# Layer 3's attention in rows of 8 queries by 16 heads, with both score terms added in one PSUM bank

## What was changed

The 8 units of 128 queries by 4 heads become 16 units; each has two score tiles whose 128 rows are 8 queries by 16 heads. For the content scores DVE spreads each query over 16 columns, with the elements of the other heads zero (widen), so one f32 matmul of depth 128 takes a tile against all keys. The relative scores come from bf16 matmuls that handle two queries at once and accumulate in the same bank, in the orientation in which the softmax reads them; the copies to SBUF and the transposes of scores are gone. The relative values are computed unit by unit, since all heads of a query lie in one unit. The values are weighed once in 4 units. The split of the keys, their write to DRAM, and the reads of keys and queries for the bf16 content matmuls are gone; the split and the round trip of the queries for the relative scores stay. The output bias is added to the residual before the units, and all products of the output projection accumulate in one bank, read once at the end.

The core of the diff (the functions that go are shown above):

```diff
-        rel = arena[:, 0:4 * H * P].rearrange("p (t c h q) -> p t c h q", t=2, c=2, h=H)
-        qd = q_st[:, 0:4, :].rearrange("p c s -> p (c s)").bitcast(BF16).rearrange("p (t h q) -> p t h q", t=2, h=H)
+        UNITS3, TILE3 = 16, 8
...
+        turned3 = arena[:, 0:4 * H * P].rearrange("p (t c n) -> p t c n", t=2, c=2)
+        q_wide = arena[:, E1 * FF1 + 4 * N:].rearrange("p (u n) -> p u n", u=UNITS3)
+        qd_flat = mA[:, 27 * P:43 * P]
+        qd = qd_flat.bitcast(BF16).rearrange("p (t h q) -> p t h q", t=2, h=2 * H)
...
+        def score_bank(u):
+            return u % 2
...
+        def content3(pe, u):
+            if u >= 2:
+                until(pe, c3["exped"], u - 1)
+            pe.wait_ge(a3["wide"], u // 2 + 1)
+            for s in range(2):
+                nc.tensor.matmul(ps[:, score_bank(u), S * s:S * s + S], q_wide[:, u, tile(s)], keys3, start=(s == 0), stop=False,
+                                 skip_group_check=True)
+        def distances3(pe, u):
+            t = u // 8
+            pe.wait_ge(a3[f"spread{t}"], 16 * 2)
+            for s in range(2):
+                for j in range(4):
+                    pair = TILE3 * (u % 8) + 4 * s + j
+                    m = S - 1 - (P * t + pair)
+                    mm = nc.tensor.matmul(ps[32 * j:32 * j + 32, score_bank(u), S * s:S * s + S], qd[:, t, :, pair], relk[:, m:m + S],
+                                          start=False, stop=True, skip_group_check=True)
+            mm.then_inc(c3["scored"].sem, 1)
+        def turn3(pe, u):
+            until(pe, c3["normed"], u + 1)
+            until(pe, c3["pool_normed"], u + 1)
+            if u >= 2:
+                until(pe, c3[f"moved{u % 2}"], u // 2)
+            out_ = ps[:, turn_bank(u), :].rearrange("p (c s n) -> p c s n", c=2, s=2)
+            for c in range(2):
                 for s in range(2):
...
+                    mm = nc.tensor.transpose(out_[:, c, s, :], prob_rows(u)[:, s, tile(c)], ident[:, :])
+            mm.then_inc(c3["turned"].sem, 1)
+        def rel_values3(pe, u):
+            t = u // 8
+            until(pe, c3[f"moved{u % 2}"], u // 2 + 1)
+            for x in range(4):
                 for c in range(2):
...
+                    for e in range(2):
+                        for ab in range(2):
+                            g, pair, i = 2 * e + ab, TILE3 * (u % 8) + 2 * x + e, 4 * (u % 8) + x
+                            at_ = 2 * H * pair + H * ab
+                            mm = nc.tensor.matmul(ps[QG * g:QG * g + H, VALUE_BANKS[t], HD * i:HD * i + HD],
+                                                  turned3[:, t, c, at_:at_ + H], relv[:, c, P * t + QH * ab + pair, :],
+                                                  start=(c == 0), stop=(c == 1), skip_group_check=True)
+            if u % 8 == 7:
+                mm.then_inc(a3["rv"], 1)
+        def weigh3_pe(pe, k):
+            t, part_ = k // 2, k % 2
+            pairs = slice(QG * part_, QG * part_ + QG)
+            for w in range(4):
+                for c in range(2):
+                    by_head = turned3[:, t, c, :].rearrange("p (x ab h) -> p h ab x", ab=2, h=H)
+                    for j in range(4):
+                        h = 4 * w + j
+                        mm = nc.tensor.matmul(ps[32 * j:32 * j + HD, 6 + t, tile(w)].rearrange("p (ab x) -> p ab x", ab=2)[:, :, pairs],
+                                              v_all[:, c, h * HD:h * HD + HD], by_head[:, h, :, pairs], start=(c == 0), stop=(c == 1),
+                                              skip_group_check=True)
+            if part_:
+                mm.then_inc(c3["weighed"].sem, 1)
...
         def l3_attn_pool(pool):
...
+            pool.wait_ge(x_done, x_before(3))
+            nc.gpsimd.memset(qd_flat, 0.0).then_inc(a3["cleared"], 1)
             pool.wait_ge(a3["keys_sb"], 1)
-            split(pool, pool_link, nc.gpsimd.tensor_copy, nc.gpsimd.tensor_tensor, keys3, keys3_rest,
-                  [kparts[:, k, :] for k in range(3)], nothing).then_inc(a3["kdone"], 1)
...
+            for u in range(UNITS3):
+                until(pool, c3["inverted"], u + 1)
+                rows = prob_rows(u)[:, 1, :]
+                nc.gpsimd.tensor_scalar(rows, rows, rsum[:, u % 4, 1:2], None, ALU.mult).then_inc(c3["pool_normed"].sem, 1)
...
+            clear_outputs(pe)
+            pe.wait_ge(a3["keys_sb"], 1)
+            content3(pe, 0)
+            content3(pe, 1)
+            pe.wait_ge(a3["distances"], 1)
+            distances3(pe, 0)
             pe.wait_ge(a3["values_sb"], 1)
-            pe.wait_ge(a3["content"], 16 * 2)
-            pe.wait_ge(a3["k_landed"], 16 * 2)
-            stream_pe(pe, A3x)
-            rel_outputs_pe(pe)
+            for n in range(UNITS3 + 2):
+                if n + 1 < UNITS3:
+                    if n:
+                        content3(pe, n + 1)
+                    distances3(pe, n + 1)
+                if 1 <= n < UNITS3 + 1:
+                    turn3(pe, n - 1)
+                if 2 <= n:
+                    rel_values3(pe, n - 2)
+                    if (n - 2) % 4 == 3:
+                        weigh3_pe(pe, (n - 2) // 4)
+            rel_turn_pe(pe, 0)
+            out_project3(pe, 0)
+            rel_back_pe(pe, 0)
+            rel_turn_pe(pe, 1)
+            out_project3(pe, 1)
+            rel_back_pe(pe, 1)
+            pe.wait_ge(a3["rf"], 2)
+            nc.tensor.matmul(ps[:, 0, 0:S], w3x[:, 3, :], rf_sb, start=False, stop=True, skip_group_check=True).then_inc(a3["y"], 1)
...
-            rel_scores_move(v, nc.vector.tensor_copy, 0)
-            stream_dve(v, A3x)
-            rel_outputs_dve(v)
+            def widen(u0, u1):
+                t, x0, n = u0 // 8, TILE3 * (u0 % 8), TILE3 * (u1 - u0)
+                src = q[:, tile(t)].rearrange("p (ab x) -> p x ab", ab=2)[:, x0:x0 + n, :]
+                nc.vector.tensor_tensor(q_wide[:, u0:u1, :].rearrange("p u (x ab h) -> p (u x) ab h", ab=2, h=H),
+                                        src.unsqueeze(3).broadcast_to([P, n, 2, H]),
+                                        heads.unsqueeze(1).unsqueeze(1).broadcast_to([P, n, 2, H]), ALU.mult).then_inc(a3["wide"], 1)
...
+            for u in range(0, UNITS3, 2):
+                widen(u, u + 2)
...
+            def maxima(u):
+                until(v, c3["scored"], u + 1)
+                nc.vector.tensor_reduce(negmax3[:, u % 4, :], ps[:, score_bank(u), :].rearrange("p (s k) -> p s k", s=2), X, ALU.max,
+                                        negate=True).then_inc(c3["maxed"].sem, 1)
+            def normalise(u):
+                until(v, c3["exped"], u + 1)
+                nc.vector.reciprocal(rsum[:, u % 4, 0:2], sums[:, u % 4, 0:2]).then_inc(c3["inverted"].sem, 1)
+                until(v, c3["inverted"], u + 1)
+                rows = prob_rows(u)[:, 0, :]
+                nc.vector.tensor_scalar(rows, rows, rsum[:, u % 4, 0:1], None, ALU.mult).then_inc(c3["normed"].sem, 1)
...
+            maxima(0)
+            for n in range(UNITS3 + 1):
+                if n + 1 < UNITS3:
+                    maxima(n + 1)
+                if n % 2 == 1:
+                    move3(v, nc.vector.tensor_copy, n - 1)
+                if n < UNITS3:
+                    normalise(n)
+            values(0)
+            values(1)
+            turned(0)
+            back(0)
+            turned(1)
+            back(1)
+            v.wait_ge(a3["y"], 1)
+            residual(v, OWN[0], ps[:, 0, 0:S], 6)
+        def move3(eng, copy, u):
+            until(eng, c3["turned"], u + 1)
+            at_ = S * (u % 8)
+            copy(turned3[:, u // 8, :, at_:at_ + S], ps[:, turn_bank(u), :].rearrange("p (c n) -> p c n", c=2)
+                 ).then_inc(c3[f"moved{u % 2}"].sem, 1)
...
+            def exps(u):
+                until(act, c3["maxed"], u + 1)
+                if u >= 6:
+                    until(act, c3["turned"], u - 5)
+                for s in range(2):
+                    last = nc.scalar.activation(prob_rows(u)[:, s, :], ps[:, score_bank(u), S * s:S * s + S], ACT.Exp,
+                                                bias=negmax3[:, u % 4, s:s + 1], accum_out=sums[:, u % 4, s:s + 1])
+                last.then_inc(c3["exped"].sem, 1)
+            def gather(t):
+                until(act, c3["weighed"], t + 1)
+                nc.scalar.copy(onorm3[t], ps[:, 6 + t, :]).then_inc(c3["gathered"].sem, 1)
+            exps(0)
+            for n in range(UNITS3 + 1):
+                if n + 1 < UNITS3:
+                    exps(n + 1)
+                if n >= 2 and n % 2 == 0:
+                    move3(act, nc.scalar.copy, n - 1)
+                if n == 12:
+                    gather(0)
+            gather(1)
         def l3_attn_sp(sp):
...
-            sp.wait_ge(a3["kdone"], 1)
-            for s0, s1, k in SLOT_PARTS:
-                sp.dma_start(kscratch[s0:s1].rearrange("s f n -> f s n"),
```

(116 more changed lines are left out.)

## The computation

```python
scores = jnp.einsum('bhqd,bhkd->bhqk', q, k)
ids = _relative_ids(Sq, Sk, MAX_REL)          # clip(i - j, -128, 128) + 128
rel_k = rel_key_table[ids]
scores = scores + jnp.einsum('bhqd,qkd->bhqk', q, rel_k)
scores = scores / jnp.sqrt(jnp.asarray(hd, scores.dtype))
attn = jax.nn.softmax(scores, axis=-1)
out = jnp.einsum('bhqk,bhkd->bhqd', attn, v)
rel_v = rel_value_table[ids]
out = out + jnp.einsum('bhqk,qkd->bhqd', attn, rel_v)
out = out.transpose(0, 2, 1, 3).reshape(B, Sq, H)
return out @ Wo + bo
```

## The kernel as it stood

| | |
|---|---|
| time, median of 3 runs | 778.23 us (776.39 to 779.58) |
| span of the profiled execution (the page's own time for it) | 779.0 us, cores from 767.6 to 779.0 us |
| PE busy | 650.9 us, 84% |
| DVE busy | 402.5 us, 52% |
| ACT busy | 324.1 us, 42% |
| POOL busy | 70.6 us, 9% |
| chain of waits, share of the span | PE 72%, DVE 12%, issue 6%, ACT 5%, DMA 3% |
| mean granted TensorE clock, this core | 0.857 |

### One profiled run, no edit

One profiled execution on the slowest core, in us unless ns is written; L12 is line 12 of the kernel. 1 busy time (PEld: TensorE's weight loads), 2 busy tenths in 40 slices (PEclk: granted clock), 3 DMA queues, 4 the chain that ended last, 5 costly groups with the idle time before them and its releaser, 6 DMA issues.

```text
span 779.0 us, 17328 instructions; the slowest of 8 cores (767.6 to 779.0 us)
## 1 busy us (share of the span) xinstructions
PE 650.9 (84%) x7370; PEld 433.6 (56%) x7370; DVE 402.5 (52%) x746; ACT 324.1 (42%) x972; POOL 70.6 (9%) x105
## 2 busy tenths in 40 slices
PE   6479989999999899988799998798594899656848
PEld 3236656333646566666567676596332745554637
DVE  2588625444534766664887893514542243402743
ACT  2235554222326765643967662222242233302341
POOL 1511110000001100010010110000600011100100
PEclk9769996999899999999999999699655555955978
DMA  6688506000203000003000002302302400400000
GB/s 182 153 178 225 179 2 217 0 1 0 92 0 55 2 2 2 2 2 55 1 3 3 2 2 81 138 1 68 121 0 50 102 1 1 164 4 3 1 0 4
DMA packets 36172, 40.79 MB, mean 52 GB/s; under 512 B 14336, under 2 KB 33536, under 8 KB 35200
## 3 DMA queue, kind: packets, MB, share of 16 engines
q1 hardware_dynamic: 36096, 39.70, 18.5%
HBM read 32.28 MB, written 5.31 MB: 48 GB/s over the span
## 4 chain that ended last, share of the span: by engine, by line
PE 72%; DVE 12%; issue 6%; ACT 5%; DMA 3%; SPq 0%; POOL 0%; DVEq 0%; ACTq 0%
PE ps L1315 7%; PE ps L1348 5%; PE ps L1120 4%; PE ps L1132 4%; PE ps L1121 4%; PE ps L1359 3%; PE ps L1303 3%; PE ps L1976 3%; PE ps L329 2%; PE ps L773 2%; PE ps L2008 2%; DVE arena L1438 2%; PE ps L1645 2%; PE ps L458 2%; PE ps L305 2%
## 5 line engine op out<-in xcount | busy, mean ns | idle before, releaser
L1421 DVE TENSOR_REDUCE negmax<-ps 128x4 f32<-128x1024 f32 (+1 forms) x64 | 69.5, 1087 | 55.9 <-PE ps L1319 36.3
L1395 ACT ACTIVATE prob<-ps,negmax 128x256 f32<-128x256 f32 (+1 forms) x176 | 77.1, 459 | 27.7 <-DVE negmax L1421 27.5
L1149 ACT ACTIVATE prob<-ps 128x512 f32<-128x512 f32 (+1 forms) x36 | 19.8, 551 | 76.6 <-PE ps L1084 52.9
L1159 DVE TENSOR_TENSOR prob<-prob,ps 128x512 f32<-128x512 f32 (+1 forms) x36 | 22.6, 628 | 55.9 <-ACT prob L1149 55.9
L830 DVE TENSOR_REDUCE km<-ps 128x2 f32<-128x512 f32 x64 | 41.2, 686 | 12.7 <-PE ps L733 11.3
L1315 PE MATMUL ps<-q_all,q_st 64*128 64x256 f32 (+1 forms) x256 | 37.0, 387 | 5.9 <-ACT prob L1395 2.5
L1395 ACT ACTIVATE km<-ps,negmax 128x256 f32<-128x256 f32 (+1 forms) x80 | 35.1, 463 | 12.1 <-DVE negmax L1421 12.1
L1120 PE MATMUL ps<-hT,mA 128*128 128x512 f32 (+1 forms) x88 | 39.4, 533 | 0.7 <-DVE km L1059 0.5
L1132 PE MATMUL ps<-prob,mA 128*128 128x512 f32 (+1 forms) x88 | 36.9, 517 | 2.4 <-DVE prob L1164 1.8
L1395 ACT ACTIVATION_READ_ACCUMULATOR prob<-ps,negmax 128x1 f32 x176 | 38.2, 217 | 0.0
L1121 PE MATMUL ps<-hT,mA 128*128 128x512 f32 (+1 forms) x88 | 37.2, 507 | 0.0
(11 more groups left out here) (356 smaller groups left out, 1326.7 us busy)
## 6 DMA issues: line engine op xcount, KB each, us to landing
arena<-in_e SPq DMA_DIRECT2D x2, 4096.0 KB, 16.0
arena<-qkscratch SPq DMA_DIRECT2D x16, 256.0 KB, 5.7
qkscratch<-arena SPq DMA_DIRECT2D x16, 192.0 KB, 5.5
mA<-in_m SPq DMA_DIRECT2D x1, 3072.0 KB, 11.7
w<-in_w SPq DMA_DIRECT2D x1, 2240.0 KB, 19.8
mA<-v_all SPq DMA_DIRECT2D x32, 64.0 KB, 2.1
w<-in_relv SPq DMA_DIRECT2D x1, 2048.0 KB, 9.5
mA<-in_m SPq DMA_DIRECT2D x1, 1920.0 KB, 12.7
```

The costliest lines, as they stand in the source:

```text
L1395: last = nc.scalar.activation(A.probs(u)[:, nk * i:nk * i + nk], ps[:, 2 * (u % 2) + p, :].rearrange("p (s k) -> p s k", s=2)[:, s, 0:nk], ...
L1421: nc.vector.tensor_reduce(negmax[:, u % 2, :], s, X, ALU.max, negate=True).then_inc(A.maxed.sem, 1)
```

## Timing with the edit

Faster: a run takes 5.4% less time than it did.

The kernel after took 736.37 us (median of 4 runs, 735.95 to 739.48), the kernel before 778.63 us in the same comparison: ratio 0.946, 95% interval 0.9421 to 0.95, so 42 us less. The profiled execution has a span of 737.7 us on its slowest core against 779.0 us. Medians here are over all runs of a kernel; ratios and intervals leave out single runs in which the cores of one die showed a lower clock.

A forecast was written before the change was run, and what follows sets the result against it. TensorE was taken to bound most of the stage. Units of 56 us, ramp and drain 6 and tail 12 end it 35 us earlier; less 2 us for moved waits, 778 less 33 gives 745 us, 80% range 731 to 760.

The forecast's parts named there:

- the queries' trip through DRAM stays in the way: Start of the stage: queries still go out to DRAM and back, so the first 9 us stay.
- 4.5 us for a unit at 1.2 GHz: Each of 16 units: content 1.9 us, relative scores 0.5, transposes 1.0, relative values 0.8, weighing 0.3.
- about 3 us at 2.4 GHz: Each unit at the high clock: TensorE work about 2.5 us, but maxima, reciprocal and POOL's 1.08 us set about 3 us.
- The share of slow units: The 16 units: a third run at the slow clock, so together they take 56 us before ramp and drain.
- a unit is long enough to hide most of the instruction fetch: Relative values inside the units: they run while other engines wait, and most instruction fetch is hidden.
- The strong way to a slower end: Units: 2.2 us issue stalls in each, clock at 1.2 GHz, content products 1.24 us; kernel 795 us. Slower had chance 0.04.
- A tail of 12 us: End of the stage: the serial turning, projecting and adding take 12 us.
- 2 us taken off: Behind the stage: waits that move there cost 2 us of the gain.
- The gain in the stage: From projection to residual add: the stage ends near 676 us instead of 711, 35 us less.

## Afterwards

### Why the prediction came out as it did

The cause of the gain. The kernel before paid about 42 us for the relative scores of layer 3: with their matmuls, their copies, the transposes of scores and the read that feeds them left out it went from 778.4 to 735.9 us, as far as the whole change did (736.4 us). Before, they were 512 matmuls with one query each in a phase of its own, 18.4 us, 16 copies, and 64 f32 transposes back into PSUM, 0.40 us each while the clock was at 1.2 GHz. Now 128 matmuls add them where the softmax reads them, 0.41 us for the 8 of a unit at 2.4 GHz, 8.2 us of TensorE's time in all; and they still wait for the queries' trip through DRAM, 10 us at the start of the stage, during which TensorE does the content products of two units and then idles for 3 us. They are cheap now and not free. Leaving out seven of eight of their matmuls moved the time to 736.6 us, no difference, but the one that stays takes 0.25 of the 0.41 us, and the trip stayed too; no run left them out of the new kernel altogether.

The second effect, and what it paid for. Spreading the 512 small products of the relative values over the units hides the fetch of their instructions: put behind the units again they took the new kernel to 754.3 us, 18 us more, in periods of 1.2 us of work and 2.5 to 2.8 us of idling, each with one packet of 16 KB on the queue that brings instructions. So of the 42 us, 24 came without the spreading and 18 with it. Those 18 us do not come on top of the 42, because the new form has dearer parts than the old form without its relative scores. Its content products are f32, 128 deep and mostly zeros, 21.3 us busy against 6.8 us of bf16 products; weighing is 9.6 against 6.0 us; and there are the 8.2 us of relative scores. In the stage TensorE is busy for 64.8 us and idle for 14.2 in the new kernel, busy for 42.3 and idle for 33.7 in the old one without relative scores: 22.5 us more work, 19.5 us less idling, a stage of 79.0 and not 76.0 us. These are busy times read from two traces; no run tested the dearer parts alone.

The steps of the prediction, one by one:

- That the queries' trip through DRAM stays in the way, 9 us: it took 10.3 us (591.7 to 602.0). Right within 1.4 us, to the worse side.
- 4.5 us for a unit at 1.2 GHz, about 3 us at 2.4 GHz, a third of the units slow, 62 us with ramp and drain: measured 59.7 us (602.0 to 661.7). The sum held, one of its reasons did not. The prediction said that at the high clock the loop through maxima, reciprocal and POOL's division sets the pace at 3 us. From 622.2 to 632.9 us TensorE was busy for 10.68 of 10.70 us, and a unit took its 2.67 us of TensorE work; inside the units the loop shows as a wait only around the last two, from 650.2 to 655.0 us, where TensorE idles 2.4 of 4.8 us. The pace was set by TensorE, whose unit at 2.4 GHz was put at 2.5 us and was 3.2: 2.67 us and its share of weighing, which was put at 0.3 us a unit and took 2.1 to 2.4 us in every fourth, 0.5 to 0.6 a unit. That 3.2 lies near the 3 us of the loop was luck, and so was part of the sum: fewer slow units than forecast made up for units that were dearer at the full clock.
- The share of slow units, a third or five of 16, was a guess: on this core 0.50 ended near 611 us, after the first two units, and came back for the last 6 us of the units' part.
- That a unit is long enough to hide most of the instruction fetch: right, 2.2 us of issue idle instead of 14.3 before the same 1024 recorded matmuls. The strong way to a slower end, a stall of 2.2 us in each unit, did not happen; the one stall inside the units was 0.49 us. The time given for that way, 795 us, does not follow from its terms either: units of 120 us in place of 56 add 64 us to 745, 809 us.
- A tail of 12 us: it took 9.0 us.
- 2 us taken off for waits that move behind the stage: no such wait came, the part behind it was 67.0 us after 68.1. This step was wrong.

Counted between the two profiled executions, 41.3 us of gain against 33, the miss is 8.3 us. The gain in the stage was forecast at 35 us and was 38.8: 3.0 from the tail, 2.3 from the units, less 1.4 for the trip through DRAM. The other 4.5 us are the 2 us taken off and 2.5 us around the stage, of which 1.4 lie ahead of it, where the change does not act; the slowest core of the two profiles is not the same one. By the medians 745 us was 8.6 us too slow, inside the range.

The clock. The strongest rival to "less work" is that the new kernel runs at 2.4 GHz through most of its units and the old one did not. In the kernel before a pair of transpose and content product took 0.62 us at the low level and 0.41 at the high one; over the 38.4 us of units at 0.50 (620.6 to 659.0 us) that is about 13 us of the 42 (38.4 times 1 less 0.41/0.62), an estimate from rows and for these units alone. It cannot be split off cleanly. A burst of dense products right before the units raised the clock to 1.00, but it was back at 0.50 after 5 us of those pairs and the kernel took 785.4 us. With plain products in place of the transposes it stayed at 0.50 for 33 us, then was 1.00 for the rest of the units, and the kernel took 789.8 us, as each plain product takes 0.72 us at 1.2 GHz in place of 0.40. So part of what the removal of the transposes brought may be clock; how large that part is, and what in the stream keeps the clock down, no run here shows.

### What to carry to other kernels

Ask of every intermediate in which orientation its reader wants it; choosing rows of 8 queries by 16 heads let one accumulation replace a phase, a copy and a transpose, and was worth 24 us even with dearer products for the other term, 42 us with the relative values spread. Put long rows of tiny matmuls between larger work: in one row, 128 matmuls and their 128 weight loads ran in 1.2 us and the next came about 4 us after the last had begun, so TensorE idled 17.4 of 27.1 us. When a unit is packed with TensorE work, check the busy share of a window before blaming the softmax loop.

### What the runs showed that was not expected

- TensorE busy for 100% of 30 us at 1.2 GHz, in three kernels (the one before, with plain products, and after a burst that had reached 2.4 GHz). In the two kernels without the score transposes, the new one and the old one without relative scores, the clock was 1.00 at 9 and 13 us behind the landing of the queries' read.
- A plain f32 product of 128 by 128 by 128 against the identity took 0.72 us at 1.2 GHz, recorded as two instructions; the transpose of the same tile 0.40 us, recorded as one.
- One bf16 matmul of 32 output rows between larger ones took 0.25 us, eight of them in four groups of output rows 0.41 us: leaving out 112 matmuls of 128 gave back nothing that four runs resolve.
